# Layer 2 differential attention: the score matmuls of the two maps issued map by map instead of alternately

## The chip, the cores and the metric

The kernel runs on one core of one Trainium2 chip. The metric is the device time of one execution in microseconds (us), as the median of several runs. TensorE (PE) multiplies into PSUM; VectorE (DVE) and ScalarE (ACT) read PSUM and write SBUF; GpSimd (POOL) and SyncE (SP) do small work and transfers. The engines run side by side, each in the order of its own program, and wait for each other on semaphores.

## The reference

The model is an audio tower of four layers, each an attention and a mixture of experts, on 4 batches of 746 positions with 128 features. The part that matters here is the attention of layer 2:

```python
qkv = x @ Wqkv + bqkv
Q1, Q2, K1, K2 = jnp.split(qkv, 4, axis=-1)
scale = 1.0 / math.sqrt(HEAD_DIM)
attn1 = jax.nn.softmax(jnp.einsum('bqd,bkd->bqk', Q1, K1) * scale, axis=-1)
attn2 = jax.nn.softmax(jnp.einsum('bqd,bkd->bqk', Q2, K2) * scale, axis=-1)
lam = jnp.exp(jnp.sum(lq1 * lk1)) - jnp.exp(jnp.sum(lq2 * lk2)) + (LAMBDA_INIT - ...)
diff_attn = attn1 - lam * attn2
V = x @ Wv + bv
out = jnp.einsum('bqk,bkv->bqv', diff_attn, V)
return out @ Wo + bo
```

Two softmax maps over the same keys are made and subtracted. Each map has queries and keys of 64 features, so two maps fill the 128 partitions.

## The kernel before

Everything is float32. A batch of 746 positions is padded to six tiles of 128 (`NT` = 6), so that layer 2 attention has 24 query tiles (`NTT` = 24). One tile is a step `s`, and the loop runs 28 steps, since later parts of a tile follow up to three steps behind.

Queries and keys of both maps lie in `qk2`: map 0 on partitions 0 to 63, map 1 on partitions 64 to 127. A score matmul of map `i` therefore uses one half of the rows of the array (a row group): `scores2(b, t)` makes 128 queries by 746 keys for each map, in two halves of 373 keys (`SC`), because a PSUM bank holds 512 float32. The scores of map 0 go to `wide[0]`, those of map 1 to `wide[1]`, each a buffer of two banks. That is four matmuls a step. The profile has two TensorE records (passes) for each float32 matmul, so that it shows eight.

A buffer is a `Ring` with two semaphores: `full`, which the last matmul into it raises (`filled`), and `free`, which its reader raises. `opened(ring)` makes TensorE wait until the last content of the ring has been read.

What TensorE does in step `s`, in this order (L948 to L990):

- `scores2(s)`;
- in half of the steps of a batch, `project2`: queries, keys or values of the next batch, into `turn[0]` and `turn[1]`;
- `side_turns`: transposes and router logits that belong to the norms of the next stages, in `turn` too;
- six transposes of the difference map of step `s - 2` (`turn_rows`, recorded at L536), which wait for VectorE's `d2` and for `turn`;
- `values2(s - 3)`: six matmuls with the values, into `accs`.

VectorE, in step `s`: the row maximum of map 0 (L2430, read from `wide[0]`), the row maximum of map 1 (`wide[1]`), then, in some steps, queries with bias (L2419), norms and logits; then for step `s - 1` the reciprocals and `d2` (L2440 to L2444); then the addition of the result to `h` (L2452).

ScalarE, in step `s`: copies of projections, then the exponential of map 0 with its maximum as bias (L1459, out of `wide[0]`, with a read of the sum after it), which frees `wide[0]`; the same for map 1, which frees `wide[1]`; then two copies of the transposes of step `s - 2` out of `turn`.

There is one `wide` buffer for each map, so the scores of step `s + 1` can't start before the exponential of step `s` has read them.

Of the kernel before, what the change touches and what calls it, by code (L numbers as in the profile page):

```python
# [142 lines left out]
def build(nc, a, xs_dram, ys_dram, out):  # L143
    ctx = ExitStack()
    with ctx:
# [7 lines left out]
        wide = [Ring(nc, ctx, f"wide{i}", [P, 2, 512]) for i in range(2)]  # L153
# [297 lines left out]
        def _(pe):  # L451
            v_n = [0]

            def opened(ring):

                if ring.fills:
                    pe.wait_ge(ring.free, ring.fills)

            def filled(ring, ins, key=None):
                ins.then_inc(ring.full, 1)  # L460
                ring.fills += 1
                fill_of[key] = (ring.full, ring.fills)
                free_of[key] = (ring.free, ring.fills)
# [5 lines left out]
            def moved(*key):  # L469

                pe.wait_ge(*free_of[key])
# [5 lines left out]
            def mm(o, l, r, start=True, stop=True):  # L477
                return pe.matmul(o, l, r, start=start, stop=stop)  # L478
# [46 lines left out]
            def xs(b, t0, n):  # L525
                return xT[:, b, HALO + t0:HALO + t0 + n]
# [16 lines left out]
            for b in range(B):  # L543
                ring = wide[b % 2]
                opened(ring)
                for half in range(2):
                    ins = mm(ring.t[:, half, 0:SC], W["tokW"][:, :], patches[0:CTX * D_IN, b, half * SC:(half + 1) * SC])
# [378 lines left out]
            for c in range(16):  # L926
                ins = mm(accs[0].t[:, 0:P], W["wvT2"][:, c, :], W["wo2"][:, c, :], c == 0, c == 15)
            filled(accs[0], ins, ("wvo",))
            opened(accs[1])
            for c in range(16):  # L930
                ins = mm(accs[1].t[0:1, 0:P], W["bv2"][:, c:c + 1], W["wo2"][:, c, :], c == 0, c == 15)
# [18 lines left out]
            def scores2(b, t):  # L950
                if t == 0:
                    for half in range(2):
                        moved("A2q", b, half)
                        moved("A2k", b, half)
                opened(wide[0])
                opened(wide[1])
                for half in range(2):
                    for i in range(2):
                        ins = mm(wide[i].t[:, half, 0:SC], qk2[64 * i:64 * i + 64, b % 2, 0, t * P:(t + 1) * P],
                                 qk2[64 * i:64 * i + 64, b % 2, 1, half * SC:(half + 1) * SC])  # L960
                        if half:
                            filled(wide[i], ins, ("S2", b, t, i))

            def values2(b, t):
                if t == 0:
# [12 lines left out]
            for s in range(NTT + 4):  # L978
                if s < NTT:
                    scores2(*divmod(s, NT))  # L980
                if s and (s - 1) % NT >= 3 and s <= NTT - NT:
                    project2((s - 1) // NT + 1, (s - 1) % NT - 3)
                if s:
                    side_turns("A2", s - 1)
                if 2 <= s < NTT + 2:
                    from_dve()
                    turn_rows(d2[:, s % 2, :], ("T2", *divmod(s - 2, NT)))
                if 3 <= s < NTT + 3:
                    values2(*divmod(s - 3, NT))
# [56 lines left out]
            for s in range(NTT + 3):  # L1046
# [7 lines left out]
                if 2 <= s < NTT + 2:  # L1054
                    b, t = divmod(s - 2, NT)
# [10 lines left out]
            for b in range(B):  # L1066
                ring = wide[b % 2]
                opened(ring)
                for half in range(2):
                    for k in range(3):  # L1070
                        ins = mm(ring.t[:, half, 0:HALF], W["rc1"][:, k, :], xs(b, half * HALF + k - 1, HALF), k == 0, k == 2)
# [3 lines left out]
            for b in range(B):  # L1075
                for half in range(2):
                    opened(turn[half])
                    for k in range(3):
                        ins = mm(turn[half].t[0:10, 0:HALF], W["rc2"][:, k, :],
                                 rcT[:, b, HALO + half * HALF + k - 1:HALO + half * HALF + k - 1 + HALF], k == 0, k == 2)  # L1080
# [1612 lines left out]
```

## Time and profile before

| what | value |
|---|---|
| median of 3 runs | 1734.11 us (1728.97 to 1737.76) |
| the profiled execution, its own time | 1731.37 us |
| its span in the trace | 1729.6 us |
| layer 2 attention loop, first to last score matmuls | 902.96 to 1031.53 us in the span |
| TensorE busy in 902 to 1032 us | 107.96 of 130 us |
| VectorE busy in 902 to 1032 us | 101.89 of 130 us |
| ScalarE busy in 902 to 1032 us | 71.47 of 130 us |

All cuts of the trace below count from the start of the span. The profiled execution took 1.8 us more than its span, and 2.7 us less than the median. In the rows, "x8" is the number of records merged into one row, and what stands in brackets is the idle time of the engine ahead of the row, with the engine and line that ended it.

### The profile page before, as it was taken

Reading aid. Unit: us, or ns where it says so; the run is one execution under the profiler, and the core shown is the slowest. Engines: PE = TensorE matmul, PEld = TensorE weight load, DVE = VectorE, ACT = ScalarE, POOL = GpSimd, SP = SyncE. Lnnn points to the kernel's source line nnn. Section 1 sums busy time; section 2 is a strip of 40 time slices with the busy share of each in tenths; the row PEclk is TensorE's granted clock in tenths of the full one; section 3 lists DMA queues with packets and bytes.
Section 4 is the critical chain, followed back from the end, with each engine's and each line's share of the span. In section 5 each row is a group of like instructions: output and inputs, shape, how many; then the busy total and the mean of one; then the engine's idle time right before and its main releaser. Section 6 shows DMA issues by size and latency. Waiting matters only on the chain.

```text
span 1729.6 us, 40608 instructions
## 1 busy us (share of the span) xinstructions
PE 1398.0 (81%) x15056; PEld 1009.6 (58%) x15056; DVE 1109.7 (64%) x2932; ACT 774.0 (45%) x1991; POOL 464.2 (27%) x458
## 2 busy tenths in 40 slices
PE   3899999989974958894947883699389778899896
PEld 2455555555553946673935562699267435688754
DVE  3698988989865426665437876555367143478757
ACT  1555555555521525561315551365145222478711
POOL 4000000000002542200751100355573024434274
PEclk8899999999995979896978996699699889999998
DMA  5324232323304210222215001123114000012221
GB/s 89 88 52 94 69 81 57 94 58 83 73 23 132 69 34 11 56 106 74 63 32 183 10 19 47 38 70 70 45 42 144 19 1 1 20 49 60 48 56 52
DMA packets 99474, 104.27 MB, mean 60 GB/s; under 512 B 18390, under 2 KB 77063, under 8 KB 98773
## 3 DMA queue, kind: packets, MB, share of 16 engines
q1 hardware_dynamic: 89365, 81.36, 17.9%
q0 software_dynamic: 9920, 20.34, 5.1%
q8 instruction: 126, 2.06, 0.5%
q14 instruction: 63, 0.52, 0.1%
HBM read 52.26 MB, written 18.31 MB: 41 GB/s over the span
## 4 chain that ended last, share of the span: by engine, by line
PE 60%; DVE 19%; issue 8%; ACT 6%; POOL 4%; DMA 2%; SPq 1%; ACTq 0%; POOLq 0%; DVEq 0%
PE wide L478 28%; PE accs L478 14%; PE turn L478 12%; POOL shared L1315 3%; ACT shared L1459 3%; DVE shared L2011 2%; DVE attn_w L2036 2%; ACT shared L1798 2%; DVE shared L2239 1%; PE turn L486 1%; DVE xn L1887 1%; PE turn L536 1%; DVE st L1869 1%; DVE nm L2430 1%; PE turn L746 1%
## 5 line engine op out<-in xcount | busy, mean ns | idle before, releaser
L478 PE MATMUL wide<-shared 128*128 128x128 f32 (+2 forms) x3104 | 431.6, 360 | 33.7 <-ACT shared L1459 20.2
L478 PEld LDWEIGHTS wide<-shared 128*128 128x128 f32 (+2 forms) x3104 | 273.0, 180 | 131.3 <-issue 72.6
L478 PE MATMUL accs<-shared 128*128 (+6 forms) x2762 | 274.0, 265 | 59.2 <-DVE shared L2188 47.2
L478 PEld LDWEIGHTS accs<-shared 128*128 128x128 f32 (+2 forms) x2762 | 250.3, 171 | 71.0 <-issue 43.4
L1298 POOL DMA_INDIRECT shared<-xs,idx x172 | 177.0, 1029 | 284.3 <-PE turn L746 150.8
L1459 ACT ACTIVATE shared<-wide,attn_w 128x746 f32<-128x746 f32 x192 | 169.4, 882 | 187.0 <-DVE attn_w L2036 186.8
L1323 POOL TENSOR_TENSOR rstd<-ve,nhalf 128x6 f32<-128x6 f32 x35 | 46.9, 1341 | 727.8 <-DVE ve L1881 715.6
L2036 DVE TENSOR_REDUCE attn_w<-wide 128x1 f32<-128x746 f32 x192 | 177.3, 924 | 59.7 <-PE wide L478 58.3
L1459 ACT ACTIVATE shared<-wide,shared 128x128 f32<-128x128 f32 x564 | 158.0, 376 | 104.2 <-PE wide L478 70.7
L2011 DVE STREAM_TRANSPOSE shared<-shared 128x768 f32<-128x768 f32 x192 | 185.5, 966 | 0.0
L1315 POOL DMA_INDIRECT shared<-ys,pos_i x138 | 142.3, 1031 | 92.6 <-issue 39.2
L1459 ACT ACTIVATE shared<-turn 128x384 f32<-128x384 f32 (+4 forms) x218 | 95.9, 460 | 49.7 <-PE turn L478 26.3
L486 PE MATMUL turn<-ident,xn 128*128 128x128 f32 x180 | 34.2, 326 | 99.4 <-issue 51.9
L486 PEld LDWEIGHTS turn<-ident,xn 128*128 128x128 f32 x180 | 23.3, 163 | 112.7 <-issue 70.7
L2224 DVE COPY shared<-shared 128x512 f32 x116 | 50.4, 435 | 59.0 <-issue 49.0
L1459 ACT ACTIVATE xT<-turn 128x384 f32<-128x384 f32 (+1 forms) x60 | 27.4, 482 | 124.6 <-PE turn L486 124.1
L478 PE MATMUL turn<-shared,w_sh 32*64 32x192 f32 x1536 | 74.6, 331 | 6.7 <-DVE h L1971 5.3
L2239 DVE TENSOR_SCALAR shared<-wide,shared 128x128 f32<-128x128 f32 x224 | 63.1, 344 | 25.8 <-ACT shared L1798 24.1
L1459 ACT ACTIVATE shared<-wide,nm 128x746 f32<-128x746 f32 (+3 forms) x72 | 57.0, 796 | 43.0 <-DVE nm L2430 33.0
L478 PEld LDWEIGHTS turn<-shared,w_sh 32*64 32x64 f32 x1536 | 57.0, 133 | 30.2 <-issue 25.6
L478 PE MATMUL accs<-shared,w_sh 32*64 32x192 f32 x1536 | 74.4, 332 | 0.0
L478 PE MATMUL accs<-shared,attn_w 32*64 32x192 f32 x1536 | 73.8, 328 | 0.4 <-issue 0.4
(318 smaller groups left out, 2406.2 us busy)
## 6 DMA issues: line engine op xcount, KB each, us to landing
attn_w<-attn_w SPq DMA_DIRECT2D x128, 96.0 KB, 2.1
w_sh<-attn_w SPq DMA_DIRECT2D x128, 96.0 KB, 2.1
ys<-shared SPq DMA_DIRECT2D x172, 64.0 KB, 1.5
shared<-in_L2w SPq DMA_DIRECT2D x32, 256.0 KB, 5.3
shared<-shared SPq DMA_DIRECT2D x30, 192.0 KB, 3.0
xs<-xn SPq DMA_DIRECT2D x14, 384.0 KB, 2.8
shared<-in_L3w SPq DMA_DIRECT2D x20, 256.0 KB, 5.7
shared<-in_L0w SPq DMA_DIRECT2D x16, 256.0 KB, 5.6
```

The lines of the kernel that those rows point to most:

```text
L478: return pe.matmul(o, l, r, start=start, stop=stop)
L486: ins = pe.transpose(turn[half].t[:, j * P:(j + 1) * P], xn[:, b * NT + 3 * half + j, :], ident[:, :])
L536: ins = pe.transpose(turn[half].t[:, (j - 3 * half) * P:(j - 3 * half + 1) * P], src[:, j * P:(j + 1) * P], ident[:, :])
L1298: pl.indirect_dma_start(xg[:, j % XG, :], None, xs_dram, bass.IndirectOffsetOnAxis(ap=idx[:, j:j + 1].bitcast(U32), axis=0), bounds_check= ...
L1315: pl.indirect_dma_start(yg[:, k + 2 - m.k, g, :], None, ys_dram[0:m.blocks * P, :], bass.IndirectOffsetOnAxis(ap=pos_i[:, k, g:g + 1].bitc ...
L1323: pl.tensor_tensor(rstd[:, :], ve[:, :], nhalf[:, :], ALU.pow).then_inc(rstd_ready, 1)
L1459: ins = act.activation(dst, src, func, **kw)
L1798: ins = act.activation(e3[:, j % 2, c, :], wide[j % 2].t[:, 0, c * P:(c + 1) * P], ACT.Exp, bias=bias[:, c, j:j + 1])
L2011: dve.transpose(pT0[:, n % 2, r % 2, r // 2, :], p0[:, g % 2, :]).then_inc(turned0, 1)
L2036: dve.tensor_reduce(nm0[:, n % 2, r:r + 1], wide[g % 2].t[:, :, 0:SC], AX.XY, ALU.max, negate=True).then_inc(max_ready, 1)
L2224: dve.tensor_copy(w1c[:, s % 2, :], w[:, bass.ds(e, 1), 0:4 * P].rearrange("p a c -> p (a c)"))\
L2239: ins = dve.tensor_scalar(r3[:, c, :], wide[j % 2].t[:, 0, c * P:(c + 1) * P], biasm[:, c, j:j + 1], -1.0, ALU.add, ALU.max)
```

## The change

`opened(wide[1])` moves from ahead of all four matmuls to between the second and the third, and the two loops change places. Before, TensorE waits for both buffers and then issues map 0 first half, map 1 first half, map 0 second half, map 1 second half. Now it waits for `wide[0]`, issues both halves of map 0, waits for `wide[1]` and issues both halves of map 1. No matmul, no operand and no PSUM place changes; each map's `full` is still raised by its own last matmul.

```diff
-                opened(wide[0])
-                opened(wide[1])
-                for half in range(2):
-                    for i in range(2):
+                for i in range(2):
+                    opened(wide[i])
+                    for half in range(2):
                         ins = mm(wide[i].t[:, half, 0:SC], qk2[64 * i:64 * i + 64, b % 2, 0, t * P:(t + 1) * P],
                                  qk2[64 * i:64 * i + 64, b % 2, 1, half * SC:(half + 1) * SC])
-                        if half:
-                            filled(wide[i], ins, ("S2", b, t, i))
+                    filled(wide[i], ins, ("S2", b, t, i))
```

TensorE's row ahead of and after the scores of step 3. The two rows at the top are the transposes of step 1's difference map, the row at the bottom is the first transpose of a norm:

```order
 L536 MATMUL turn1<-ident,shared 128x128 [waits turn1_free]
 L536 MATMUL turn1<-ident,shared 128x128 x2
-L478 MATMUL wide0<-shared 128x373 [waits wide1_free,wide0_free]
-L478 MATMUL wide1<-shared 128x373
-L478 MATMUL wide0<-shared 128x373
+L478 MATMUL wide0<-shared 128x373 [waits wide0_free]
+L478 MATMUL wide0<-shared 128x373
+L478 MATMUL wide1<-shared 128x373 [waits wide1_free]
 L478 MATMUL wide1<-shared 128x373
 L486 MATMUL turn0<-ident,xn 128x128 [waits turn0_free,xn_ready]
```

The wait for `wide1_free` has moved two matmuls down, and the first matmul of map 1 now stands behind both of map 0.

The same in a step with a projection (step 5), where `accs1` is the value product of step 1 and the row at the bottom is the projection of the next batch's keys:

```order
 L478 MATMUL accs1<-shared 128x128 [waits accs1_free,turn1_free,turn0_free]
 L478 MATMUL accs1<-shared 128x128 x5
-L478 MATMUL wide0<-shared 128x373 [waits wide1_free,wide0_free]
-L478 MATMUL wide1<-shared 128x373
-L478 MATMUL wide0<-shared 128x373
+L478 MATMUL wide0<-shared 128x373 [waits wide0_free]
+L478 MATMUL wide0<-shared 128x373
+L478 MATMUL wide1<-shared 128x373 [waits wide1_free]
 L478 MATMUL wide1<-shared 128x373
 L478 MATMUL turn0<-xT,w_wqk2 128x384 [waits turn0_free]
```

Nothing around the four matmuls has moved; the programs of VectorE, ScalarE, GpSimd and SyncE are the same as before.

## Rows read from the trace of the kernel before

**Rows 1.** The page: busy time of TensorE, and the chain that ended last
```profile
PE 1398.0 (81%) x15056; PEld 1009.6 (58%) x15056; DVE 1109.7 (64%) x2932; ACT 774.0 (45%) x1991; POOL 464.2 (27%) x458
...
PE 60%; DVE 19%; issue 8%; ACT 6%; POOL 4%; DMA 2%; SPq 1%; ACTq 0%; POOLq 0%; DVEq 0%
```

**Rows 2.** Busy time by stretch: length, engines, granted clock, DMA share, GB/s
```profile
902.00:1032.00 130.00, 107.96 (x671) 74.49 (x672) 101.89 (x291) 71.47 (x163) 14.79 (x10) 0.95 0.22 68
902.00:919.00 17.00, 9.32 (x37) 4.93 (x36) 12.68 (x37) 6.59 (x16) 4.52 (x3) 0.70 0.63 191
```

**Rows 3.** Waits from 900 to 1045 us: engine, releaser: us, times, longest
```profile
DVE nm L2430 <- PE wide L478: 17.9, 14, 4.1
...
PE wide L478 <- ACT shared L1459: 12.4, 7, 3.0
```

**Rows 4.** TensorE in order of time, waiting scores, steps without idle time, a wait for queries
```profile
907.47 2.86 PE L478 MATMUL wide<-shared 64*128 64x373 f32 x8 [2.98 <-ACT shared L1459]
913.28 2.86 PE L478 MATMUL wide<-shared 64*128 64x373 f32 x8 [2.95 <-ACT shared L1459]
...
930.14 1.53 PE L478 MATMUL wide<-shared 64*128 64x373 f32 x8
...
951.16 1.53 PE L478 MATMUL wide<-shared 64*128 64x373 f32 x8 [1.17 <-ACT shared L1459]
...
962.94 1.53 PE L478 MATMUL wide<-shared 64*128 64x373 f32 x8
964.39 1.56 PE L478 MATMUL turn<-xT,w_wqk 128*128 128x384 f32 x4
966.07 1.10 PE L536 MATMUL turn<-ident,shared 128*128 128x128 f32 x6
967.00 1.50 PE L478 MATMUL accs<-shared 128*128 128x128 f32 x12
968.44 1.53 PE L478 MATMUL wide<-shared 64*128 64x373 f32 x8
...
995.49 0.98 PE L536 MATMUL turn<-ident,shared 128*128 128x128 f32 x6 [2.19 <-DVE shared L2419]
...
1013.49 1.53 PE L478 MATMUL wide<-shared 64*128 64x373 f32 x8
```

**Rows 5.** TensorE in narrow cuts, at 962.90, 963.66 and 963.97 us
```profile
962.94 0.58 PE L478 MATMUL wide<-shared 64*128 64x373 f32 x2
...
963.35 0.80 PE L478 MATMUL wide<-shared 64*128 64x373 f32 x4
...
963.67 0.80 PE L478 MATMUL wide<-shared 64*128 64x373 f32 x4
```

**Rows 6.** TensorE in a narrow cut of layer 0's value products, 82.33 us
```profile
82.16 0.39 PE L478 MATMUL turn<-shared,attn_w 32*64 32x192 f32 x4
82.19 0.39 PE L478 MATMUL accs<-shared,attn_w 32*64 32x192 f32 x4
82.34 0.32 PE L478 MATMUL turn<-shared,attn_w 32*64 32x192 f32 x1
```

**Rows 7.** ScalarE in order of time: map 1's exponential, and what follows it
```profile
950.05 0.87 ACT L1459 ACTIVATE shared<-wide,nm 128x746 f32<-128x746 f32 x1
...
950.91 0.87 ACT L1459 ACTIVATE shared<-turn 128x384 f32<-128x384 f32 x2
```

**Rows 8.** VectorE in order of time: row maxima, and what stood ahead
```profile
910.33 1.78 DVE L2430 TENSOR_REDUCE nm<-wide 128x1 f32<-128x746 f32 x2 [0.42 <-PE wide L478]
...
916.14 1.78 DVE L2430 TENSOR_REDUCE nm<-wide 128x1 f32<-128x746 f32 x2 [1.13 <-PE wide L478]
...
948.23 1.77 DVE L2430 TENSOR_REDUCE nm<-wide 128x1 f32<-128x746 f32 x2
...
952.69 1.78 DVE L2430 TENSOR_REDUCE nm<-wide 128x1 f32<-128x746 f32 x2 [1.08 <-PE wide L478]
...
958.24 1.77 DVE L2430 TENSOR_REDUCE nm<-wide 128x1 f32<-128x746 f32 x2
```

## The prediction, made before the changed kernel ran

> **What bounds the kernel now.** I read the page first: TensorE is busy 81% of the span and carries 60% of the chain that ended last, VectorE 19% [rows 1]. The change touches one loop alone, layer 2 attention, so everything is read from there. Over its 130 us TensorE is busy 107.96 us, VectorE 101.89 and ScalarE 71.47 [rows 2]. No engine is saturated, two are close, and they take turns in setting the pace. From the first scores to the last are 902.96 to 1031.53 us, 128.6 us for 23 steps, 5.6 us a step.
>
> The second view is TensorE in order of time. Its steps are of three kinds, told apart by what stands ahead of the scores and between them:
> - In 7 of the 24 steps the scores wait for ScalarE, 12.4 us in all [rows 3], with 2.98, 2.95 and 1.17 us among them [rows 4]. That is the wait for both `wide` buffers, and the later of the two is map 1's.
> - In 8 steps TensorE has no idle time at all from one start of scores to the next. The step from 962.94 to 968.44 is one, the first of the eight starts at 930.14 and the last at 1013.49 [rows 4]; between them are 935.64, 968.44, 979.13, 997.74 and 1003.24. Five more (919.09, 951.16, 973.90, 984.52 and 1008.70) have only 0.3 to 0.8 us of idle time inside.
> - In the rest, TensorE waits in the transposes, mostly for VectorE's queries, as the 2.19 us at 995.49 [rows 4].
>
> So a gain can only come from the 7 steps of the first kind, and a loss only counts in the 8 to 13 steps of the second.
>
> **The change, part by part.** Nothing is added or removed: 24 steps keep their four matmuls and both waits. Two things move: the wait for `wide[1]`, and map 1's first matmul, which now stands behind map 0's second.
>
> *What the order costs on TensorE.* The eight passes of a step take 1.53 us [rows 4]. The narrow cuts show how: two passes start at 962.94, and the next pairs start at 963.35, 963.67 and (out of the last row, which begins at 963.67 and has four) some 0.31 us later [rows 5]. So the passes run in four slots, two at a time, one on each row group; the first slot lasts 0.41 us, the others 0.31. If map 1 starts n slots later than map 0, its last pass ends n slots later: 0.31, 0.63, 0.94 or 1.25 us for n = 1, 2, 3, 4. The upper end, 1.25 us, would be the two maps one after the other with nothing shared. The lower end is no cost, if map 1 still runs beside map 0 although it is issued later.
>
> Which n it is depends on how far TensorE looks past matmuls whose half of the array is occupied. The program has both passes of one matmul together, then those of the next. Two passes of one matmul use the same rows and can't run together, so the second record at 962.94 can only be map 1's first pass, and it started ahead of map 0's second pass [rows 5]. TensorE thus passed over one waiting pass at least. Layer 0's value products show more: they are issued in turn to eight parts of the array, two passes each, and eight passes start in the first row pair (82.16 and 82.19) before the first second pass at 82.34 [rows 6]. The eighth of them overtook seven waiting second passes. In the changed order map 1's first pass has only three waiting passes ahead of it (map 0's second, third and fourth). If what TensorE can hold is one store for all, seven is more than three and n is 0. If each part of the array has a place of its own for one waiting pass, the eighth was held up by none either, and in the new order map 0's third pass blocks the road until the second has started: map 1 then starts with map 0's third, n = 2. The rows allow both. I take n = 0, since the row with seven overtaken passes is the farthest that the trace shows, and keep n = 2 for the range.
>
> [...]
>
> With n = 0 the sum of this part is 0: in the steps without idle time both buffers have long been free, and map 1 ends where it did.
>
> *What the earlier start gives.* Map 0's exponential ends 0.86 us ahead of map 1's (map 1's starts at 950.05, the next activation at 950.91) [rows 7]. In the 7 waiting steps map 0's scores can start that much earlier: 7 x 0.86 = 6.0 us at the very most. But map 1 still waits for the same release and takes the same slots behind it, and what TensorE has next (projections, transposes) stands behind map 1, so TensorE's own path gains nothing. The gain goes through VectorE: it can take map 0's maximum while map 1's scores are made, and map 1's maximum at once after them instead of 0.85 us later (two maxima take 1.78) [rows 8]. That needs an idle VectorE. Ahead of the maxima of the 7 steps it was idle 0.42, 1.13, 1.34, 0, 1.08, 0 and 0 us (the zero at 948.23, for instance) [rows 8]; the part below 0.86 adds up to 0.42 + 3 x 0.86 = 3.0 us. And it needs a next step that waits for ScalarE as well, or the earlier exponential frees a buffer that nobody waits for: that leaves the steps at 907.47 and 913.28, 0.42 + 0.86 = 1.3 us. I take 1 us, between 0 and 3.0.
>
> *The rest of the change.* VectorE and ScalarE keep their order. The moved wait holds up TensorE's queue only where the old one did. With n up to 2, map 1's scores come at most 0.63 us late, and VectorE is then still busy with map 0's maximum (0.85 us), so it sees nothing. Costed at nothing; at n = 3 it would be 0.94 - 0.85 = 0.1 us.
>
> *The clock.* From 902 to 919 us the granted clock is 0.70 of full, and the scores at 907.47 and 913.28 take 2.86 us instead of 1.53 [rows 2, 4], after a TensorE with much idle time. The change leaves that idle time nearly as it is. If the clock rose one such step sooner or later, that would be 1.3 us either way; it goes into the range.
>
> *Sum.* Own time of the profiled execution 1731.4; cost 0, gain 1.0; 1730.4 us. The median stands 2.7 us above the profiled execution, so 1733.1, **1733 us** beside the median of 1734.1.
>
> **The rivals.**
> *(a) Two slots late (n = 2).* Each step of the second kind grows by 0.63 us: 8 x 0.63 = 5.0 us, with the five nearly full steps 13 x 0.63 = 8.2. Steps of the third kind absorb it, since there TensorE waits for VectorE anyway; at 958.24 VectorE took up its maxima without having waited [rows 8], so it lags behind TensorE and doesn't notice. I take 5 us, and 1734.1 + 5 = 1739. With n = 1 it would be 2.5 to 4.1 us, 1737. For it: a place for one waiting pass is the least that the rows need. Against: nothing but the seven overtaken passes, which fit it too.
> *(b) Slower: map 1 starts only with map 0's last pass or behind it.* The place is the eight steps without idle time; the price is 0.94 us, so 7.5 us, and 12.2 with the five others; with 0.1 us for the late maximum in between about 10 us, 1744. It passes 0.5% (8.7 us) from 9.3 steps on that pay in full, which is one or two more than the clean eight. At n = 4 (1.25 us) eight steps give 10 and thirteen 16 us. Against it is that a pass of map 1 overtakes one of map 0 in every step today.
> *(c) Faster by more than thought.* All 7 waiting steps gain the whole 0.86 us, 6.0 us, and the clock rises one step sooner, 1.3: 1727. VectorE's missing idle time ahead of three of the seven maxima speaks against it. Even this is 0.4%, within what a measurement can't tell from no change.
> *(d) The change doesn't do what it says.* That is the forecast in part: "in succession" holds for the program, not for the array, where the maps go on side by side.
>
> **How the numbers follow.** Forecast (n = 0) 0.50; (a) with n = 1 or 2 0.30; (b) 0.14; (c) 0.06. The medians of three runs of this kernel lie within 1728.97 and 1737.76, so about 0.5%, 8.7 us, is what can be told from no change. The forecast (1731 to 1734) and (a) (1737 to 1742) are both "same", with a small part of (a) above the bound; of (b) somewhat more than half is slower. Slower: 0.03 for (a)'s upper end, 0.09 of (b), 0.03 of scatter: 0.15. Faster: mostly scatter and (c): 0.05. Same: 0.80. The range goes from 1728, the upper part of (c) and scatter below the forecast, to 1742, the upper end of (a) with 8.2 us; it leaves out most of (b).
>
> **What would show it.** In the trace after, in a step without idle time: if the eight passes still take 1.5 us with two starting at once, n is 0; 2.2 us is n = 2, 2.5 us is n = 3, 2.8 us is n = 4. In the waiting steps, the first passes of map 0 should start some 0.86 us ahead of map 1's, so that the eight spread over 1.53 + 0.86 = 2.4 us. VectorE's wait of 17.9 us for the scores should fall by 1 to 3 us and TensorE's 12.4 us for ScalarE by about 6 us, as the part of it ahead of map 0. The loop should end between 3 us earlier and no later. I am wrong if steps such as that of 962.94 grow from 5.50 us to over 5.8; then map 1 doesn't run beside map 0, and the price is 8 to 13 times the growth. A difference outside 902 to 1045 us would come from something that I haven't seen.

## The result and the profile after

| | before | after |
|---|---|---|
| first timing, 18 and 18 runs, median | 1732.80 us (1726.15 to 1738.49) | 1727.76 us (1725.11 to 1729.93) |
| its ratio | | 0.9971, 95% interval 0.9962 to 0.9981 |
| second timing, 23 and 12 runs, median | 1731.19 us (1727.93 to 1735.95) | 1730.01 us (1726.98 to 1734.23) |
| its ratio | | 0.9991, interval 0.9981 to 1.0001 |
| span of the profiled execution | 1729.6 us | 1726.1 us |

The first timing puts the gain at 5.0 us (3.3 to 6.6 by the interval), the second at 1.2, and by its ratio at 1.6 (-0.2 to 3.3). A recorded ratio isn't the quotient of the two medians, and the two can differ by 0.15%. Both timings lie within 0.5% of no change, but some gain, by my estimate 2 to 4 us, is real: two half versions of the change, below, show it again. The forecast was 1733 with a range from 1728; the 1727.76 of the first timing lies 0.24 us below the range, the 1730.01 of the second inside it.

The page of the changed kernel (busy times, then the chain that ended last) has the shares of [rows 1] but for one point in PEld and in ACT's part of the chain:

```profile
PE 1402.1 (81%) x15044; PEld 1012.9 (59%) x15056; DVE 1110.3 (64%) x2932; ACT 774.0 (45%) x1991; POOL 464.2 (27%) x458
...
PE 60%; DVE 19%; issue 8%; ACT 5%; POOL 4%; DMA 2%; SPq 1%; ACTq 0%; POOLq 0%; DVEq 0%
```

Busy time by stretch in the loop, columns as in [rows 2]:

```profile
902.00:1032.00 130.00, 114.59 (x670) 78.55 (x671) 103.78 (x297) 70.48 (x160) 13.43 (x9) 0.93 0.22 68
902.00:919.00 17.00, 12.95 (x36) 7.35 (x36) 14.59 (x40) 6.56 (x15) 3.17 (x2) 0.60 0.79 238
```

TensorE is busy 6.6 us more than before with the same work. That isn't progress. In the waiting steps map 0's passes now run ahead alone, so that the same eight passes fill 2.38 us instead of 1.53 (the row at 947.97 below), and up to 3.71 at a granted clock of 0.50 (the row at 909.25; 0.50 from 909 to 913 us). The granted clock of the first 17 us fell from 0.70 to 0.60.

The waits of the stretch from 900 to 1045 us that answer to [rows 3]:

```profile
DVE nm L2428 <- PE wide L478: 17.0, 13, 4.8
...
PE wide L478 <- ACT shared L1457: 6.1, 5, 2.1
```

TensorE's wait for ScalarE ahead of the scores fell by 6.3 us (12.4 to 6.1), as forecast (about 6), VectorE's for the scores by 0.9 (17.9 to 17.0), just under the 1 to 3 that I named. So map 0's scores do start earlier, and little of that shows as less waiting on VectorE.

TensorE in order of time, the rows that answer to [rows 4]:

```profile
903.95 3.19 PE L478 MATMUL wide<-shared 64*128 64x373 f32 x8 [2.02 <-ACT shared L1457]
909.25 3.71 PE L478 MATMUL wide<-shared 64*128 64x373 f32 x8 [2.10 <-ACT shared L1457]
...
914.36 3.48 PE L478 MATMUL wide<-shared 64*128 64x373 f32 x8
...
947.97 2.38 PE L478 MATMUL wide<-shared 64*128 64x373 f32 x8 [0.32 <-ACT shared L1457]
...
960.60 1.53 PE L478 MATMUL wide<-shared 64*128 64x373 f32 x8
962.06 1.56 PE L478 MATMUL turn<-xT,w_wqk 128*128 128x384 f32 x4
963.73 1.10 PE L536 MATMUL turn<-ident,shared 128*128 128x128 f32 x6
964.67 1.50 PE L478 MATMUL accs<-shared 128*128 128x128 f32 x12
966.11 1.53 PE L478 MATMUL wide<-shared 64*128 64x373 f32 x8
```

A waiting step at a granted clock of 1.00 (947.97) now spreads its eight passes over 2.38 us, that is 1.53 plus the 0.85 between the two exponentials; the idle time ahead of it is 0.32 instead of 1.17. A step without idle time takes 5.51 us from scores to scores (960.60 to 966.11), before 5.50. TensorE in narrow cuts at 960.60, 961.33 and 961.65 us of that step, as in [rows 5]:

```profile
960.60 0.59 PE L478 MATMUL wide<-shared 64*128 64x373 f32 x2
...
961.01 0.80 PE L478 MATMUL wide<-shared 64*128 64x373 f32 x4
...
961.33 0.80 PE L478 MATMUL wide<-shared 64*128 64x373 f32 x4
```

Two passes start at once, the next pairs 0.41 and 0.73 us later: four slots of two passes. I take the two as one of each map, since in e9 (below) the four passes of one map alone started one at a time, at 973.45, 973.87, 974.18 and 974.50 us. "In succession" holds for the program alone. That is n = 0.

VectorE's first row maxima of the loop, as in [rows 8]:

```profile
907.26 1.77 DVE L2428 TENSOR_REDUCE nm<-wide 128x1 f32<-128x746 f32 x2
912.13 1.80 DVE L2428 TENSOR_REDUCE nm<-wide 128x1 f32<-128x746 f32 x2 [0.21 <-PE wide L478]
917.25 1.78 DVE L2428 TENSOR_REDUCE nm<-wide 128x1 f32<-128x746 f32 x2 [1.96 <-PE wide L478]
923.18 1.78 DVE L2428 TENSOR_REDUCE nm<-wide 128x1 f32<-128x746 f32 x2 [1.10 <-PE wide L478]
```

Counted from the loop's first scores (900.40, before 902.96), the third pair of maxima starts at 11.73 us, before at 13.18: a lead of 1.45 us, about the 1.3 that I had for the steps at 907.47 and 913.28. The fifth pair starts at 22.78, and before at 22.48, by this row of its trace:

```profile
925.44 1.78 DVE L2430 TENSOR_REDUCE nm<-wide 128x1 f32<-128x746 f32 x2 [1.10 <-PE wide L478]
```

The lead is gone. In between stand the scores of 914.36, which took 3.48 us, with map 1's wait inside and at a granted clock of 0.50 (914 to 918 us). The same ones before:

```profile
919.09 1.53 PE L478 MATMUL wide<-shared 64*128 64x373 f32 x8 [1.83 <-ACT shared L1459]
```

The clock of 0.50 isn't all of it: two kernels whose granted clock is 1.00 from 902 to 919 us lose the lead at the same place (e5 and e10, below).

### The profile page after: what moved, and what is told of

It is laid out like the page before. It is cut to its first block, busy times and chain, and to the rows that moved or that the text cites. A ratio compares the mean times of both kernels' runs of the same rounds, so it can differ in the third digit from the quotient of the medians.

```text
span 1726.1 us, 40572 instructions
## 1 busy us (share of the span) xinstructions
PE 1402.1 (81%) x15044; PEld 1012.9 (59%) x15056; DVE 1110.3 (64%) x2932; ACT 774.0 (45%) x1991; POOL 464.2 (27%) x458
## 3 DMA queue, kind: packets, MB, share of 16 engines
q1 hardware_dynamic: 89365, 81.36, 17.9%
## 4 chain that ended last, share of the span: by engine, by line
PE 60%; DVE 19%; issue 8%; ACT 5%; POOL 4%; DMA 2%; SPq 1%; ACTq 0%; POOLq 0%; DVEq 0%
PE wide L478 28%; PE accs L478 15%; PE turn L478 12%; POOL shared L1313 3%; ACT shared L1457 2%; DVE shared L2009 2%; DVE attn_w L2034 2%; ACT shared L1796 2%; DVE shared L2237 1%; PE turn L486 1%; PE turn L536 1%; DVE xn L1885 1%; DVE st L1867 1%; SPq L1183 1%; DVE nm L2428 1%
## 5 line engine op out<-in xcount | busy, mean ns | idle before, releaser
L478 PE MATMUL wide<-shared 128*128 128x128 f32 (+2 forms) x3104 | 438.0, 361 | 27.7 <-ACT shared L1457 14.3
L478 PE MATMUL accs<-shared,w_sh 32*64 32x192 f32 x1536 | 74.5, 333 | 0.0
L478 PE MATMUL turn<-shared,attn_w 32*64 32x192 f32 x1536 | 73.4, 327 | 0.5
```

## Where the time went: the loop and what lies behind it

I cut each profile in three: up to the loop's first scores, the loop (to the first maximum of step 23), and from there to the end of the span. "Early start" means that map 0 doesn't wait for `wide[1]` in the steps at the loop's start. The last column is how long after the loop's end the granted clock comes back to 1.00. All in us; e1 and so on are the experiments below, and "before x4" the profile of before with its three repeats.

| kernels | ahead | loop | behind | clock back after |
|---|---|---|---|---|
| both buffers waited for: before x4, e1, e4 | 900.6 to 904.8 | 130.5 to 132.1, mean 131.5 | 696.1 to 697.1, mean 696.45 | 74.3 to 75.1 |
| early start: after x4, e2, e3 | 897.9 to 903.3 | 130.95 to 131.11, mean 131.0 | 693.5 to 694.7, mean 694.4 | 68.2 to 68.5 |

The loop gives 0.5 us. Another 2.0 us come from behind it, where both programs do exactly the same. The part ahead is the same program too; its means differ by 1.2 us, which is within its scatter.

The 2.0 us can be seen at one place, in the next stage. TensorE in order of time, before:

```profile
1101.31 1.91 PE L478 MATMUL wide<-shared 128*128 128x128 f32 x8
...
1103.99 2.04 PE L478 MATMUL wide<-shared 128*128 128x128 f32 x8 [0.55 <-ACT shared L1459]
1105.82 1.92 PE L478 MATMUL accs<-shared 128*128 x8
...
1107.74 1.14 PE L478 MATMUL wide<-shared 128*128 128x128 f32 x8
```

and the same four groups after:

```profile
1098.91 1.55 PE L478 MATMUL wide<-shared 128*128 128x128 f32 x8
...
1101.59 1.13 PE L478 MATMUL wide<-shared 128*128 128x128 f32 x8 [1.02 <-ACT shared L1457]
1102.55 1.06 PE L478 MATMUL accs<-shared 128*128 x8
...
1103.56 1.06 PE L478 MATMUL wide<-shared 128*128 128x128 f32 x8
```

From the first to the fourth are 6.43 us before and 4.65 after. The first of them starts 67.9 us behind the loop's end before and 67.5 after, so the two profiles differ by 2.2 us up to here. Over the whole part behind they differ by 1.6, as the rest of the span scatters. The third group takes 1.92 us before and 1.06 after, and the granted clock is 0.50 there before (1105 to 1107 us) and 1.00 after (1101.6 to 1104.6). By stretch, behind the loop, before:

```profile
1049.00:1066.00 17.00, 7.57 (x20) 3.31 (x20) 8.84 (x43) 2.63 (x5) 1.32 (x1) 0.53 0.36 113
1066.00:1070.00 4.00, 0.53 (x1) 0.00 (x0) 2.97 (x20) 0.00 (x0) 0.00 (x0) 0.88 0.01 2
1070.00:1107.00 37.00, 13.79 (x90) 11.62 (x91) 26.68 (x62) 4.39 (x13) 8.18 (x8) 0.50 0.06 15
...
1107.00:1112.00 5.00, 5.00 (x43) 5.00 (x43) 2.09 (x7) 2.47 (x9) 1.99 (x2) 0.91 0.14 39
```

and after:

```profile
1045.00:1055.00 10.00, 4.29 (x10) 1.44 (x10) 3.94 (x27) 1.53 (x3) 1.32 (x1) 0.52 0.66 200
1055.00:1059.00 4.00, 0.60 (x7) 0.44 (x6) 2.48 (x22) 0.81 (x2) 0.00 (x0) 0.93 0.00 0
1059.00:1100.00 41.00, 12.66 (x77) 9.11 (x78) 33.46 (x88) 1.27 (x2) 6.31 (x7) 0.50 0.04 10
...
1100.00:1105.00 5.00, 3.98 (x35) 3.77 (x35) 1.42 (x5) 3.89 (x15) 2.39 (x3) 1.00 0.10 30
```

TensorE is busy less than half of all but the last stretch of each, and there the granted clock lies at or near 0.50, but for 3 to 4 us in between near 1.00. It comes back after the next stage's dense matmuls have begun (before, TensorE is busy 7.88 us of the ten from 1095, still at 0.50). Before, that is at 1107.9 us (the 0.91 of the last row is 0.50 up to there), 74.5 us behind the loop's end (1033.43); after, it is at 1100, 68.5 us behind it (1031.45). So fewer of the dense matmuls ran at 0.50 after the change. This divides seventeen profiles: where the clock was back 68 to 69 us after the loop (8 profiles) the part behind took 693.5 to 694.7 us, where it took 74 to 75 us (9 profiles) 696.0 to 697.2. The two others are e8 (69.4 and 694.5 us) and e9 (70.0 and 696.2), in which map 1's last scores stand behind the point of the cut by 1.6 us more.

## The experiments

### The order alone, and the wait alone

Old place of the waits, new order (e1, with `filled` behind the inner loop as in the change); then old order, new place of the wait (e2):

```diff
                 opened(wide[0])
                 opened(wide[1])
-                for half in range(2):
-                    for i in range(2):
+                for i in range(2):
+                    for half in range(2):
...
```

> Both waits stay ahead of the scores, as before; only the order changes, map 0's two halves and then map 1's. Theory (the gain is map 0's early start, which VectorE uses): no early start, so 0 us against before, within 2 us; the eight passes take 1.53 us in every step, as in the changed kernel. Rival (the order itself changes something, such as when map 0 ends or when the clock rises): the whole 5 us of the change, about 1728 us. If map 1 really were three slots late it would be 5 to 12 us slower.

```diff
                 opened(wide[0])
-                opened(wide[1])
                 for half in range(2):
                     for i in range(2):
+                        if i == 1 and half == 0:
+                            opened(wide[1])
...
```

> The alternate order stays; only the wait for wide[1] moves, to just ahead of map 1's first half. So map 0's first half starts early, but its second half stands behind the wait. Theory (VectorE needs all of map 0): both maps end when they did before, 0 us within 1 to 2 us, though the first passes in the waiting steps start some 0.86 us early. Rival (the gain is that TensorE works sooner and is granted its clock sooner): about half or more of the 5 us.

The order alone: 1732.12 us against 1732.37, ratio 0.9998 (0.9988 to 1.0008). It costs nothing, as n = 0 says. The wait alone: 1728.76, ratio 0.9979 (0.9970 to 0.9988), so it gives the gain in the old order too. I had expected nothing of it, since map 0's second half stands behind the wait. That was wrong: once the wait is over, map 0 has only that half to do. In the step at 945.48 of e2's trace (eight passes in 2.38 us) the last start of two passes together is at 946.76, two more follow one by one at 947.07 and 947.39, and VectorE begins with map 0's maximum at 947.28, when the last has not begun. Its third pair of maxima starts 11.73 us behind the first scores, as in the changed kernel. The early start is what counts, the order is not. But the rival of e2, that TensorE works sooner and the clock answers to that, had named half or more of the 5 us, and 3.6 us fit it too. e2 doesn't tell the two apart; e5 and e10 below speak for the clock.

### Which steps

The change in the first four steps alone (e3), and in all but these (e4):

```diff
+                succ = b == 0 and t < 4          # e4: not (b == 0 and t < 4)
                 opened(wide[0])
-                opened(wide[1])
+                if not succ:
+                    opened(wide[1])
+                for n in range(4):
+                    i, half = divmod(n, 2) if succ else (n % 2, n // 2)
+                    if succ and n == 2:
+                        opened(wide[1])
...
```

> The change in the first four steps of the loop alone (batch 0, tiles 0 to 3), the other twenty as before. My account has the gain in the two or three waiting steps at the start of the loop: the theory expects most of the gain here, 1.3 us at full clock and up to 4 us, 1728 to 1731 us. If the gain is spread over the whole loop, a sixth of it: under 1 us.

> The complement: the first four steps as before, the change in the other twenty. The theory expects little, 0 to 1.5 us faster, since there VectorE had no idle time ahead of three of the four maxima that follow a wait. If the gain sits in the later waiting steps, 3 to 5 us faster.

First four: 1728.91 us against 1732.37, 3.5 us, ratio 0.9965 (0.9948 to 0.9981), which would be 6. All others: 1731.86, ratio 0.9998 (0.9986 to 1.0009). The whole gain hangs on the steps at the loop's start, where I had placed it. But it can't be taken there alone, for there a lead of 1.45 us was given back by the fifth step. From the fifth step on e3's program is that of the kernel before, and yet its part behind the loop is 694.5 us against 696.1 to 697.1.

### Profiles of both kernels again

Both kernels unchanged, to see what repeats.

> The kernel before once more, for a second profile. By the profiles so far the part from the first scores to the last maxima is 130.5 to 131.7 us with the kernel's old order at the loop's start, the part after them 696.1 to 696.3 us, the part ahead of the first scores 902.3 to 903.3 us. Theory (the gain sits in and behind the loop): 696 us again behind the maxima. Rival (those parts scatter by themselves): a value near 694.

> The changed kernel once more. Profiles of the kernels with an early start in the first four steps had 131.0 to 131.1 us in the loop and 693.5 to 694.6 behind it. Theory: the same again. Rival: a value near 696. The part ahead of the first scores, 897.9 to 903.1 us so far, has the same program in all kernels and should scatter around the same mean.

> The kernel before a third time, for another profile: how long the low-clock stretch in the first steps is (10.2, 17.1, 10.2 and 13.7 us in the four profiles with the old order there), and the part behind the last maxima (696.1 to 696.7 us). Theory: the stretch scatters, the part behind stays near 696. Rival: both parts scatter across the values of the changed kernel.

> The changed kernel a third time, for a profile. Part ahead of the first scores: 900.4 and 901.7 us so far, against 903.0, 904.8 and 901.4 us in the kernel before, with the same program. Theory: this part only scatters, so values of 900 to 905 us are as likely here as there. Rival: it stays 2 us shorter in the changed kernel. Loop: 131.0 us again; behind it 694.6 us again.

> The kernel before a fourth time, for a profile: the same three parts. Theory: ahead of the first scores anything from 898 to 905 us; loop 130.5 to 132.1; behind it 696.2 to 696.7.

> The changed kernel timed once more beside the kernel before. The two parts that the profiles show to differ give 0.5 us (loop) and 2.1 us (behind it), 2.6 in all; the first measurement gave 5.0 with 3.3 to 6.6. If the parts are the whole, the ratio comes out nearer to 0.9985; if there is more, near 0.997 again.

They are in the table of the three parts. Single times were 1735.34, 1730.91 and 1731.26 us for before, 1729.13 and 1730.53 for after, and the last run is the second timing in the table on top. A single profile misleads here: in the first pair the loop was 0.6 us longer after the change (131.05 against 130.47), and only the other profiles show 130.47 to be the odd one. Its granted clock over the 130 us from the first scores is 0.95, and in all eleven others of the table 0.93; the five others with the old wait have a mean of 131.7 us, 0.7 above the early start.

### The clock at the loop's start

Six identity matmuls into a free `accs` buffer behind the scores of steps 0 to 2, where TensorE waits for ScalarE. e5 and e11 put them into the kernel before, e10 into the changed one, e6 also puts 40 ahead of the loop's first norm:

```diff
+            def filler(ring, n):
+                opened(ring)
+                for _ in range(n):
+                    mm(ring.t[:, 0:P], ident[:, :], ident[:, :])
...
                     scores2(*divmod(s, NT))
+                if s < 3:
+                    filler(accs[s % 2], 6)
...
```

> The kernel before, with six matmuls of the identity by itself (unused part of accs, results unread) behind the scores of steps 0, 1 and 2, where TensorE waits some 3 us for ScalarE. No data wait changes. If the gain of the change comes from TensorE's clock (it works sooner, so that the clock falls later or rises sooner), the low stretch of 10 to 17 us at the loop's start gets shorter, the scores of steps 1 and 2 take 1.53 in place of 2.86 us, and 2 to 5 us are gained. If the gain comes from VectorE's early maximum, 0 us, or a loss of up to 1 us.

> The changed kernel with the same fillers and with forty more such matmuls ahead of the loop, where TensorE waits 17 to 19 us for the norm of batch 0. By the clock theory the 8.3 to 9.1 us from the norm's transposes to the first scores fall to about 6 and the low stretch in the first steps disappears: 3 to 6 us faster than the changed kernel. If the clock doesn't matter there, as fast as the changed kernel.

> The changed kernel with the six identity matmuls behind the scores of steps 0, 1 and 2, and nothing else: both gains in one kernel. By the clock theory the low stretch in the first steps disappears, and the loop up to the last maxima takes 127 to 128 us in place of 131.0. The part behind is 693.5 to 696.5, as the loop's end falls. So 1 to 4 us faster than the changed kernel, 1724 to 1727 us. If the clock were no part of it: as fast as the changed kernel, 1728.

> The kernel before with fillers in steps 0, 1 and 2, timed beside the changed kernel on the same chip, as the fastest so far (1726.2 against 1727.8 us, measured apart). Its parts were 127.6 us in the loop and 693.5 us behind it, 4 and 3 us under the kernel before: 4 to 7 us faster than before and 1 to 4 us faster than the changed kernel.

| kernel | median | ratio to before | loop | behind |
|---|---|---|---|---|
| e5, old order with fillers | 1726.23 | 0.9974 (0.9958 to 0.9989) | 127.6 | 693.5 |
| e11, the same again | 1726.28 | 0.9970 (0.9958 to 0.9982) | 127.6 | 694.5 |
| e6, changed, fillers and 40 ahead | 1728.78 | 0.9981 (0.9969 to 0.9992) | 128.4 | 696.0 |
| e10, changed, fillers | 1729.61 | 0.9998 (0.9985 to 1.0011) | 128.4 | 697.2 |

TensorE by stretch, then in order of time, in e5:

```profile
902.00:919.00 17.00, 12.12 (x84) 8.61 (x81) 14.31 (x39) 7.46 (x18) 3.18 (x2) 1.00 0.69 210
```

```profile
903.00 1.60 PE L478 MATMUL accs<-ident 128*128 128x128 f32 x12
906.05 1.53 PE L478 MATMUL wide<-shared 64*128 64x373 f32 x8 [1.45 <-ACT shared L1466]
...
911.34 1.53 PE L478 MATMUL wide<-shared 64*128 64x373 f32 x8 [2.23 <-ACT shared L1466]
```

With work in the three waits the granted clock stays at 1.00 (before 0.70), the scores take 1.53 us instead of 2.86, and the loop is 3.9 us shorter than before's 131.5. That is three times the 1.3 us that I allowed for the clock. With the change on top the loop is 3.2 us shorter than before's as well, but behind it the clock comes back only after 74.3 us (e6, e10), with e5 and e11 after 68.3 to 68.4: the two gains don't add. I had expected 1724 to 1727 us of e10, and e6 3 to 6 us under the changed kernel; both missed. The forty matmuls ahead in e6 left the way from the norm's transposes to the first scores at 8.8 us, where I had expected about 6.

e5 and e10 also show what the early start is worth when the clock stays at 1.00. The scores of steps 3 and 4 in e5 (first scores at 901.55):

```profile
915.92 1.53 PE L478 MATMUL wide<-shared 64*128 64x373 f32 x8 [0.86 <-ACT shared L1466]
...
920.71 1.53 PE L478 MATMUL wide<-shared 64*128 64x373 f32 x8
```

and in e10 (first scores at 900.63):

```profile
914.05 2.38 PE L478 MATMUL wide<-shared 64*128 64x373 f32 x8
...
919.70 1.53 PE L478 MATMUL wide<-shared 64*128 64x373 f32 x8
```

In step 3 the early start is ahead by 0.95 us (13.42 against 14.37 behind the first scores), in step 4 by 0.09 (19.07 against 19.16): map 1 and all that stands behind it on TensorE came no sooner. VectorE's maxima agree, in e6 and e11 too: the fourth pair starts 0.92 us sooner, the fifth 0.1. So VectorE's lead is worth some 0.1 us to the rest of the loop, and not 1; the loop's 0.5 us, like the 2.0 behind it, may then be the place of the low-clock stretches, which no run here separates.
The kernel of e5 and e11 is the fastest of this study: on one chip, with shared runs of the kernel before (1731.19), it took 1726.28 and the changed kernel 1730.01.

### A delay at the loop's end

Three identity matmuls, 0.66 us, behind the scores of step 20 of the changed kernel (e7). If the gain behind the loop hangs on when the loop ends against the clock, a small delay must undo it:

```diff
+                if s == 20:
+                    filler(accs[s % 2], 3)
```

> The changed kernel with three identity matmuls (0.66 us of TensorE at full clock, results unread) behind the scores of step 20, in a stretch where TensorE has no idle time. So the loop ends some 0.7 us later, as late as with the old order. By the clock theory (the 2 us gained behind the loop hang on when the loop ends against the clock's changes) the part behind the last maxima goes back from 694.5 to about 696 us, and 2 to 3 us are lost in all, from a delay of 0.66. If the part behind is shorter for another reason, 0.7 us are lost: 694.5 stays.

1731.04 us against 1731.03, ratio 1.0000 (0.9986 to 1.0014): no gain is left to see, though the interval still reaches the 0.9991 of the second timing. The loop takes 131.9 us and the part behind 697.2, so 0.66 us of work cost 0.85 there and 2.8 behind it, 3.6 together against the means of the early start. Busy time by stretch in e7:

```profile
1047.00:1064.00 17.00, 8.00 (x20) 3.32 (x20) 8.70 (x41) 2.63 (x5) 1.32 (x1) 0.52 0.36 110
...
1068.00:1105.00 37.00, 14.24 (x92) 12.07 (x93) 26.31 (x60) 4.60 (x13) 8.18 (x8) 0.50 0.06 15
```

These are the 17 and 37 us of before, and the clock is back 74.4 us after the loop. So 0.66 us of work near the loop's end was enough to turn the part behind it, by this one profile, and e3 shows that an early shift does it too. Whether the delay or the added work of TensorE turned it isn't separated, and why the clock answers so isn't shown. The loop's length alone doesn't decide: e5 and e11 end it 127.6 us after its first scores, e6 and e10 128.4, all sooner than the rest, and the two pairs fall on different sides.

### How far TensorE looks past waiting passes

Map 0's halves cut into 1, 2, 4 or 8 matmuls by `t % 4` (e8), so that 4, 8, 16 or 32 passes of map 0 stand in the program ahead of map 1. The added matmuls lengthen the kernel:

```diff
                     opened(wide[i])
+                    w = -(-SC // (1, 2, 4, 8)[t % 4]) if i == 0 else SC
                     for half in range(2):
+                        for c in range(0, SC, w):
...
```

> The changed order, with map 0's scores cut into 1, 2, 4 and 8 pieces a half by turns of the step (the same product, in more matmuls), so that 3, 7, 15 or 31 waiting passes stand ahead of map 1's first. If TensorE holds one store of waiting passes for all parts of the array (the forecast's reading), map 1 starts with map 0's first pass at 3 and 7, and at 15 and 31 as far as the store reaches. If each row group had a place for few passes, map 1 would come later and later by the number of pieces. The time is of no interest.

One run, 1760.88 us. The passes of `wide` by shape, of the stretches 955.73 to 957.16 and 955.73 to 957.20 us (16 passes ahead), 1002.58 to 1005.74 and to 1005.78 (32), 939.67 to 940.43 and to 940.47 (8):

```profile
L478 PE MATMUL wide<-shared x12: 269/272/345, 955.7 to 957.1; 64*128 64x94 f32 x10, 64*128 64x91 f32 x2
L478 PE MATMUL wide<-shared x14: 269/272/577, 955.7 to 957.2; 64*128 64x94 f32 x11, 64*128 64x91 f32 x2, 64*128 64x373 f32 x1
...
L478 PE MATMUL wide<-shared x28: 282/285/306, 1002.6 to 1005.6; 64*128 64x47 f32 x26, 64*128 64x44 f32 x2
L478 PE MATMUL wide<-shared x30: 282/285/577, 1002.6 to 1005.7; 64*128 64x47 f32 x27, 64*128 64x44 f32 x2, 64*128 64x373 f32 x1
...
L478 PE MATMUL wide<-shared x4: 318/320/423, 939.7 to 940.3; 64*128 64x187 f32 x2, 64*128 64x186 f32 x2
L478 PE MATMUL wide<-shared x6: 318/320/577, 939.7 to 940.4; 64*128 64x187 f32 x3, 64*128 64x186 f32 x2, 64*128 64x373 f32 x1
```

The shape with 373 keys is map 1. It is missing after 12 of 16 passes and there with the 13th; of 32 it comes with the 29th, of 8 with the 5th. In all three cuts exactly three passes of map 0 still wait when map 1 gets past them (8 less 5, 16 less 13, 32 less 29), and map 1 has not started in the cuts that end with four waiting. With all of map 0's eight passes ahead the scores took 2.27 us (at 939.69), with four 1.53 (at 945.94). The changed kernel has exactly three waiting ahead of map 1 when map 0's first pass is running, and the two start together (two passes at 960.60): n is 0. By my estimate from these three counts there is nothing to spare, and one more float32 matmul for map 0 would let map 1 start only with map 0's third pass (6 less 3). The passes of a float32 matmul come in pairs, so these runs can't tell "three waiting passes" from "the second pass of the running matmul and one whole matmul".

### The maps really one after the other

Map 1 waits for map 0's `full` (e9):

```diff
                     opened(wide[i])
+                    if i:
+                        pe.wait_ge(*fill_of["S2", b, t, 0])
```

> The changed order, with map 1's first matmul waiting until map 0's scores are done, so that nothing runs side by side. This is the price that the forecast put on the worst case: 1.25 us a step and the wait's own latency, in 8 to 13 steps, so 10 to 18 us slower than before, 1742 to 1750 us. If TensorE isn't what bounds the steps without idle time, under 5 us.

1754.82 us against 1731.03, ratio 1.0131 (1.0116 to 1.0145). TensorE in order of time, two scores in a row without idle time:

```profile
973.45 3.16 PE L478 MATMUL wide<-shared 64*128 64x373 f32 x8
...
980.58 3.16 PE L478 MATMUL wide<-shared 64*128 64x373 f32 x8
```

The first of them in narrow cuts, at 973.45, 973.87, 974.18, 974.50 and 975.15 us:

```profile
973.45 0.58 PE L478 MATMUL wide<-shared 64*128 64x373 f32 x1
...
973.45 0.89 PE L478 MATMUL wide<-shared 64*128 64x373 f32 x2
...
973.87 0.79 PE L478 MATMUL wide<-shared 64*128 64x373 f32 x2
...
974.18 0.79 PE L478 MATMUL wide<-shared 64*128 64x373 f32 x2
...
975.12 0.55 PE L478 MATMUL wide<-shared 64*128 64x373 f32 x1
```

One pass starts at 973.45, where before the change two started together at 962.94 [rows 5]. Map 0's next three start at 973.87, 974.18 and 974.50, each by itself, and map 1's first at 975.12. So the two passes of a matmul, and the two matmuls of a map, took turns here, and a second start in the same slot needed the other map.

The scores take 3.16 us instead of 1.53, the step 7.13 instead of 5.5. The 23.8 us are nearly 24 times 1.0: even steps with idle time pay in part, more than the 10 to 18 us that I took from rival (b). Of the 1.63 us more a step, 1.25 are the four slots and the rest comes with the added wait. So this is an upper bound for what the change would have cost if it did on the array what it does in the program.

## Why the prediction was right and where it was wrong

- **What the order costs on TensorE: right in its number.** n = 0: the narrow cuts, the 1.53 us, the 5.51 us step and the order alone (0.9998) all say so. Rivals (a) and (b) fall. The premises of the reading of [rows 5] were measured only later: passes of one map don't start together (e9: 0.42, 0.31 and 0.32 us apart), and how many of them wait decides when the other map starts (e8: with the 5th pass of 8, the 13th of 16, the 29th of 32). The reading behind the number, "one store for all, seven is more than three", was wrong: with seven waiting, map 1 did not start beside map 0's first pass in e8. Layer 0's seven overtaken passes [rows 6] were, by the kernel's order, one for each of seven parts of the array; of one part, three were passed in e8, and four in none of its cuts. Only the small count of this kernel made both readings agree, so the number was luck in part. Neither was the alternative right, a place for one waiting pass: e8 has three.
- **What the earlier start gives: the right steps, a mis-sized term.** The waits were as told: 6.3 us less waiting ahead of the scores, 0.9 less on VectorE, some 1.4 us of lead in the first waiting steps, and nothing from the later ones (e4). But the step took that lead of VectorE as a gain of 1 us for the loop, though it had said that TensorE's own path gains nothing. At a granted clock of 1.00, 0.1 us of it is left in the next step (e5, e10). The loop's profiles give 0.5 us, which need not be this gain.
- **The clock: the step that failed.** It said that the change leaves the idle time nearly as it is, and that the clock is worth 1.3 us either way, within 902 to 919 us; the sum took it at nothing. Both were too narrow. The idle time ahead of the scores fell by 6.3 us, and the granted clock of 902 to 919 us went from 0.70 to 0.60. And 2.0 us came from behind the loop, most of them between 1100 and 1108 us, from the same instructions at 1.00 instead of 0.50 of the clock. In e7, 0.66 us of work undid it. Behind 1045 us I had only means over 200 us, and there the clock lies at 0.50 for 37 us and into the next dense matmuls. My own last sign, a difference outside 902 to 1045 us as something that I haven't seen, is what happened.
- **The rest of the change** at nothing: the order alone shows it.
- **The sum.** 1.1 us forecast against 2.5 from the parts of the six and six profiles, 5.0 in the first timing and 1.2 in the second. Beside the gain, the term that leads from the profiled execution to the median was mis-sized: 2.7 us, from three runs, where the 18 runs of the first timing make it 1.4 (1732.80 against 1731.37). With these 1.3 us less, the range would have begun at 1726.7 and held the 1727.76. So that the first timing falls out by 0.24 us, and the second doesn't, says little; the missing gain behind the loop says more. "Within 0.5%" holds, by the wrong share of causes. The low end of the range stood even above rival (c)'s own 1727, and nothing in it came from outside the loop. Rival (c) had the size of the first timing, but not its place.
- **Open.** What separates 2.5 us from 5.0: e2 and e3 measured 3.6 and 3.5 us, and the part ahead of the loop scatters by 7 us over profiles of the same program. Why the clock falls and rises where it does wasn't settled.

## What to carry to other kernels

When an edit moves work by under a microsecond, look at the granted clock of the stages behind it too, not only at the edited one: here 0.66 us of work cost 3.6 (e7), 2.8 of them behind the loop, where TensorE was busy 14.24 of 37 us at a granted clock of 0.50 (1068 to 1105 us) ahead of the dense matmuls. Where an edit puts matmuls of one row group ahead of the other's, find in narrow cuts with which pass the other group starts: here with the first when three more waited (960.60 in the changed kernel), and with the 5th of 8, the 13th of 16 and the 29th of 32 (e8). An earlier start on one engine is to be followed into the next step before it is counted: here the lead of 0.95 us in step 3 was 0.09 in step 4 (e5 against e10), where map 1 and what stands behind it hadn't moved. Eighteen useless matmuls in three waits of the busiest engine were worth more here than the better order (1726.28 us in e11 against 1730.01, from 1731.19), but the two gains didn't add (1729.61 in e10, ratio 0.9998).

## What the hardware showed that I had not expected

- In e8 map 1 started when exactly three passes of map 0 still waited, at 47, 94 and 187 keys a pass alike.
- 0.66 us of matmuls at step 20 cost 3.6 us over the profile's parts, and the timing shows no gain any more (e7).
- Eighteen identity matmuls in three waits took the granted clock from 0.70 to 1.00 and the time from 1732.2 to 1726.2 us (e5), and again from 1731.2 to 1726.3 (e11).
- The changed kernel against the one before gave 0.9971 once and 0.9991 once, with intervals that only touch: the 95% interval of the first timing (0.9962 to 0.9981) doesn't cover what the second gave.
